# A two-layer kernel with routed experts: expert tiles interleaved with the batch pipeline

## Chip, core and metric

The kernel runs on one core of a Trainium2 chip. The metric is the device time of one execution in microseconds. Before the change the median of three runs is 1140.3 us (1140.16 to 1141.88).

## What is computed

x has 16 batches of 512 tokens with 256 features. Two layers are added to it, each on a normalized input.

```python
# layer 1
x_proj = clip(layer_norm(x_norm) @ W_in.T, -5, 5); x_ssm, gate = split(x_proj)   # 384 + 384
h = clip(h * decay + x_t * B * 0.1, -5, 5)          # a scan over the 512 tokens of a batch
y = clip(einsum('bid,id->bi', h, C), -5, 5)
out = clip(ys * tanh(gate) @ W_out.T, -5, 5)
x = x + layer_norm(out)
# layer 2, on layernorm(x), 8192 tokens
probs = softmax(x @ router_w.T); topk_w, sel = top_k(probs, 2)     # 2 of 8 experts
h = einsum('td,eid->tei', x, w1); y = h[512:] * silu(h[:512])
x = x + einsum('tei,ehi,te->th', y, w2, combine)
```

Only the two experts of a token are computed. The 16384 pairs of token and expert fill at most 71 tiles of 256 rows.

## The kernel before

It has two stages, one after the other. In the **batch stage** every engine runs the same `step` (SyncE line 424, GpSimd 529, ScalarE 596, VectorE 1041, TensorE 1168) 22 times. In one step seven batches are at seven different points: statistics (`STATS`), projection (`PROJECT`), scan, out-projection, residual, routing and placing, one step apart each (line 362). x̂, the normalized input, is split into two fp16 halves: TensorE turns it with an identity (line 1232), ScalarE writes the high half (644), TensorE subtracts it with `minus_id` (1244) and ScalarE writes the low half (653). 36 matmuls per batch project it (1164). VectorE scans (850) and multiplies by the gate (854). TensorE multiplies by W_out in fp32 (1180), POOL takes the inverse roots (523), ScalarE normalizes (593). Routing turns r (1190), multiplies it by the router (1200), and VectorE picks the two experts and their rows. POOL scatters the 512 rows twice by 8 indirect DMAs into `placed_rows` in HBM, sorted by expert (513). The first 8 steps also round one expert's w1 or w2 into fp16 halves each.

When all rows are placed, VectorE lists the tiles, SyncE pads the regions' ends (455), and the **tile stage** runs 71 tiles. A tile is read with a DMA transpose (465) and a small DMA of tokens and weights (469). TensorE computes `hidden` for half 0 and half 1 (24 matmuls of 256 columns each, line 1302 to 1305) and then `combined` of the tile before (24, line 1317 to 1321). ScalarE does silu (692) and the fp16 high half (700), VectorE the product (1101), the low half (1110) and the weighting (1120), POOL two adding scatters into the output (568), the second tile's only after the first's have landed.

Every engine runs its instructions in order, and waits on semaphores that the others raise. The register with a tile's expert is read by `value_load` on every engine (703, 1128, 1326), ahead of the waits of that tile.

## Time and profile before

| | us |
|---|---|
| median of three runs | 1140.3 |
| the profiled execution | 1140.98, its span 1139.2 |
| busy: TensorE, VectorE, GpSimd, ScalarE | 919.2, 697.0, 591.4, 460.8 |
| batch stage, up to the last scatter | about 0 to 542 |
| tile stage on TensorE | 558.5 to 1118.3 |

The page has the busy time of each engine over the whole span; the two stages have different limits, so the rows below take them apart. In an idle time the name behind the arrow is what ended it.

### The profile page before, as it was taken

The numbers are of one execution on the slowest core, as the hardware profiler recorded it, in microseconds if no ns is written. First come the engines' busy times: TensorE is split into PE (matmuls) and PEld (weight loads), VectorE is DVE, ScalarE is ACT, GpSimd is POOL, SyncE is SP. The second block draws the span as 40 slices with busy tenths as digits, with TensorE's granted clock in tenths as the row PEclk, the third lists the DMA queues.
The fourth block names the chain that finished last, engine by engine and source line by source line (L and its number), as shares of the span: only waits on it lengthen the run. The fifth ranks groups of instructions, "written<-read, shape, count | busy, mean of one in ns | idle before, by whom it ended". The sixth has DMA issues, their size and how long they took to land.

```text
span 1139.2 us, 23590 instructions
## 1 busy us (share of the span) xinstructions
PE 919.2 (81%) x6780; PEld 722.9 (63%) x6788; DVE 697.0 (61%) x1667; ACT 460.8 (40%) x771; POOL 591.4 (52%) x472
## 2 busy tenths in 40 slices
PE   2687877776777678422399999999999999999994
PEld 2344554444444445321288888888888888888883
DVE  3369999999899999764044444444444444444542
ACT  1666766665566565221132232322323223232231
POOL 1124488788878887886024343343433434333344
PEclk9898889899889998755699999999999999999998
DMA  4222243433333332222425454554545445554450
GB/s 130 64 90 93 93 133 111 127 116 115 112 123 124 115 115 75 82 90 97 128 30 71 59 74 64 71 69 62 70 66 70 66 65 73 67 70 69 67 72 2
DMA packets 157895, 96.57 MB, mean 85 GB/s; under 512 B 103392, under 2 KB 151392, under 8 KB 157792
## 3 DMA queue, kind: packets, MB, share of 16 engines
q1 hardware_dynamic: 131200, 60.97, 21.3%
q0 software_dynamic: 26592, 34.24, 17.8%
q8 instruction: 62, 1.02, 0.4%
q14 instruction: 41, 0.34, 0.1%
HBM read 31.50 MB, written 46.88 MB: 69 GB/s over the span
## 4 chain that ended last, share of the span: by engine, by line
PE 54%; DVE 21%; issue 9%; POOL 6%; ACT 6%; DMA 3%; SPq 1%; DVEq 1%; POOLq 0%; ACTq 0%
PE PO L1317 6%; PE PT L1302 6%; PE PT L1303 6%; PE PT L1305 6%; PE PG L1303 5%; PE PO L1321 5%; PE PG L1305 5%; PE PO L1319 5%; PE PG L1302 5%; DVE state L850 4%; POOL placed_rows L513 4%; DVE pick L1022 3%; PE PG L1164 2%; DVE stats L794 2%; POOL rstd L523 1%
## 5 line engine op out<-in xcount | busy, mean ns | idle before, releaser
L568 POOL DMA_INDIRECT out<-state,r x142 | 221.2, 1558 | 374.8 <-DVE state L1120 333.5
L1101 DVE SCALAR_TENSOR_TENSOR xs<-PT,up_scale,xs 128x512 f32<-128x512 f32 x71 | 53.3, 751 | 247.5 <-ACT xs L692 247.5
L513 POOL DMA_INDIRECT placed_rows<-rbuf,slot x128 | 176.6, 1380 | 41.9 <-issue 40.3
L692 ACT ACTIVATE xs<-PT,w_inv 128x512 f32<-128x512 f32 x71 | 48.8, 687 | 291.3 <-PE PT L1305 291.2
L523 POOL TENSOR_TENSOR rstd<-var,mhalf 128x4 f32<-128x4 f32 x48 | 76.7, 1597 | 99.0 <-DVE var L809 39.9
L1180 PE MATMUL PO<-wo,gate 128*128 128x256 f32 x384 | 103.6, 426 | 18.0 <-DVE o L959 17.7
L1180 PEld LDWEIGHTS PO<-wo,gate 128*128 128x128 f32 x384 | 83.2, 220 | 39.1 <-issue 16.9
L1101 DVE SCALAR_TENSOR_TENSOR xs<-PG,up_scale,xs 128x512 f32<-128x512 f32 x71 | 53.3, 751 | 75.5 <-ACT xs L692 75.5
L1110 DVE TENSOR_TENSOR gate<-xs,gate 128x512 f16<-128x512 f32 x142 | 96.8, 681 | 0.0
L1164 PE MATMUL PG<-xh_t,wih 128*128 128x512 f16 x192 | 64.3, 419 | 32.8 <-ACT xs L663 30.9
L1317 PE MATMUL PO<-w2h,gate 128*128 x568 | 88.7, 276 | 1.4 <-DVE gate L1110 1.4
L692 ACT ACTIVATE xs<-PG,w_inv 128x512 f32<-128x512 f32 x71 | 48.8, 688 | 94.3 <-PE PG L1305 94.3
L700 ACT CAST gate<-xs 128x512 f16<-128x512 f32 x142 | 86.3, 608 | 0.3 <-DVE xs L1101 0.3
L1321 PE MATMUL PO<-w2l,gate 128*128 x568 | 85.2, 273 | 0.0
L1319 PE MATMUL PO<-w2h,gate 128*128 x568 | 85.2, 273 | 0.0
L1120 DVE TENSOR_SCALAR state<-PO,r,y_inv 128x256 f32<-128x256 f32 x142 | 70.7, 539 | 7.4 <-issue 4.9
L1302 PE MATMUL PG<-xhat,w1h 128*128 128x256 f16 x280 | 68.7, 273 | 0.0
L1303 PE MATMUL PG<-xhat,w1h 128*128 128x256 f16 x280 | 68.7, 273 | 0.0
L1303 PE MATMUL PT<-xhat,w1h 128*128 128x256 f16 x280 | 68.7, 273 | 0.0
L1302 PE MATMUL PT<-xhat,w1h 128*128 128x256 f16 x280 | 68.7, 273 | 0.0
L1317 PEld LDWEIGHTS PO<-w2h,gate 128*128 128x128 f16 x568 | 54.9, 97 | 18.7 <-issue 1.9
L1232 PE MATMUL PT<-ident,xhat 128*128 128x128 f32 x128 | 19.9, 305 | 54.2 <-ACT xhat L593 38.6
(204 smaller groups left out, 2224.5 us busy)
## 6 DMA issues: line engine op xcount, KB each, us to landing
x_in<-x SPq DMA_DIRECT2D x16, 512.0 KB, 4.2
stage<-w_t SPq DMA_DIRECT2D x8, 1024.0 KB, 4.9
x_res<-x SPq DMA_DIRECT2D x16, 512.0 KB, 5.9
out<-x_res SPq DMA_DIRECT2D x16, 512.0 KB, 2.8
stage<-w_t SPq DMA_DIRECT2D x8, 512.0 KB, 5.1
placed_rows<-pad_row SPq DMA_DIRECT2D x9, 266.0 KB, 2.8
out<-state,r POOLq DMA_INDIRECT x142, 3.8
placed_rows<-rbuf,slot POOLq DMA_INDIRECT x128, 2.8
```

The lines of the kernel that those rows point to most:

```text
L513: pool.indirect_dma_start(out=placed, out_offset=bass.IndirectOffsetOnAxis(ap=slot[par][:, k, c:c + 1], axis=0), in_=rbuf[par][:, c, :], i ...
L568: pool.indirect_dma_start(out=out_rows, out_offset=bass.IndirectOffsetOnAxis(ap=tb_token[n][:, g, :], axis=0), in_=y_out[i][:, g, :], in_o ...
L692: act.activation(act_tile[i][:, cs, :], GA[h][:, :].rearrange("p (k q) -> p k q", k=2), ACT.Silu, scale=w1_inv[:, bass.ds(e, 1)].bitcast(F ...
L1101: dve.scalar_tensor_tensor(out=act_tile[i][:, cs, :], in0=UP[h][:, :].rearrange("p (k q) -> p k q", k=2), scalar=up_scale[:, bass.ds(e, 1) ...
L1110: dve.tensor_tensor(ytl[i][:, cs, :], act_tile[i][:, cs, :], yth[i][:, cs, :], ALU.subtract).then_inc(s_yl, 1)
L1180: ins = pe.matmul(PO[h][:, (c % 2) * D:(c % 2 + 1) * D], gate[par][:, k, c * P:(c + 1) * P], wo[:, k, :], start=(k == 0), stop=(k == NC - 1))
L1302: pe.matmul(out_ap, w1h[:, k, cols], xt[i][:, k, :], start=(k == 0), stop=False)
L1303: pe.matmul(out_ap, w1h[:, k, cols], xt[i][:, KD + k, :], start=False, stop=False)
L1305: ins = pe.matmul(out_ap, w1l[:, k, cols], xt[i][:, k, :], start=False, stop=(k == KD - 1))
L1317: pe.matmul(out_ap, yth[i][:, k, rows], w2_part(w2h, e)[:, k, :], start=(k == 0), stop=False)
L1319: pe.matmul(out_ap, ytl[i][:, k, rows], w2_part(w2h, e)[:, k, :], start=False, stop=False)
L1321: ins = pe.matmul(out_ap, yth[i][:, k, rows], w2_part(w2l, e)[:, k, :], start=False, stop=(k == KI - 1))
```

## The change

The tiles no longer wait for the last batch. The program is written out as 19 steps of 12 sections, in one order that all engines share. In step s, batch s is projected (`bp`), s-1 scanned and out-projected (`bs`), s-2 routed (`br`), s-3 placed (`bx`). `share` gives the sections their thirds of tiles: none in steps 0 to 4, 2 tiles in steps 5, 6 and 17, 4 tiles in steps 7 to 16 (one third in each section), 25 tiles in step 18. Thirds are `hidden` half 0, half 1, and `combined` of the tile before. Full tiles are listed after every second batch.

x̂ is written as an fp16 pair by ScalarE and VectorE and turned by four DMA transposes from SBUF to SBUF, issued by SyncE; the turns with identities are gone. x stays in four buffers `xb`, is loaded once, and the residual is added in it. The weighting of a tile's output moves from VectorE to ScalarE, with a small product on VectorE. Two experts are rounded in each of the steps 0 to 3. PSUM: the tiles rotate over four banks `HB`; out-projection and the turns of r share one bank `PU`. The expert register is read inside `gates` and `products`, behind their waits.

```diff
+    FULL = [max(0, TOP * L * (b + 1) // TT - (E - 1)) for b in range(NB)]
+    PASS_AT = [b for b in range(2, NB, 2)] + [NB - 1]
...
+    STEPS = NB + 3
+    per_step = [0] * 5 + [2, 2] + [4] * (NB - 6) + [2]
+    per_step.append(NT - sum(per_step))
...
+    def share(s, k):
+
+        n = 3 * per_step[s]
+        if s == STEPS - 1:
+            cut = [n * q // 40 for q in range(SECTIONS)] + [n]
+        else:
+            cut = [n * q // SECTIONS for q in range(SECTIONS + 1)]
+        return [divmod(3 * began[s] + t, 3) for t in range(cut[k], cut[k + 1])]
...
+        at = third_at[max(0, j - 2), 0]
+        earliest = (placed_by[j] + 3) * SECTIONS + 1
...
-        decay_row = sb("decay_row", [P, NC, L])
-        x_in = [sb(f"x_in{i}", [P, CT, D]) for i in range(2)]
-        x_res = [sb(f"x_res{i}", [P, CT, D]) for i in range(2)]
+        xb = [sb(f"xb{i}", [P, CT, D]) for i in range(NX)]
         xhat = sb("xhat", [P, CT, D])
-        xh_t = sb("xh_t", [P, KD, L], F16)
-        xl_t = sb("xl_t", [P, KD, L], F16)
...
+            def turn_x(b):
+                sp.wait_ge(s_xlo, b + 1)
+                if b >= 1:
+                    sp.wait_ge(s_proj, 2 * NC * b)
+                for c in range(CT):
+                    sp.dma_start_transpose(xT[:, :, c * P:(c + 1) * P], xpair[:, c, :]).then_inc(s_xT, 16)
...
                 if j >= XB:
                     sp.wait_ge(s_hid, 2 * (j - XB + 1))
                 at = sp.value_load(tile_row[0:1, j:j + 1], min_val=0, max_val=E * REGION)
@@ -466,101 +465,89 @@
                 if j >= TB:
                     sp.wait_ge(s_yout, j - TB + 1)
                     sp.wait_ge(s_add[(j - TB) % 2], 16 * NG * ((j - TB) // 2 + 1))
-                sp.dma_start(tb[n], placed[bass.ds(at, TT), D:D + E + 1]
+                sp.dma_start(tb_f[n][:].bitcast(I32), placed[bass.ds(at, TT), D:D + E + 1]
...
-            for j in range(NT):
-                load_tile(j)
+            for s in range(STEPS):
+                bp, bs, br, bx = stages(s)
+                for k in range(SECTIONS):
+                    if k == 0 and 2 <= s + 1 < NB:
+                        load_x(s + 1)
+                    if k == 3 and br is not None:
+                        store_out(br)
+                    if k == 4 and bp is not None:
+                        turn_x(bp)
...
+                    for j in load_after.get(s * SECTIONS + k, ()):
+                        load_tile(j)
...
+                    if k == 0 and bx is not None:
+                        scatter(bx, 3, 3)
+                    if k == 1 and bx is not None:
+                        scatter(bx, 6, 2)
+                    if k == 2 and bp is not None:
+                        roots(bp, 0, s_a_var, s_a_rstd, s_xhat)
+                    if k == 3 and br is not None:
+                        roots(br, 2, s_r_var, s_r_rstd, s_r)
+                    if k == 6 and bs is not None:
+                        roots(bs, 1, s_c_var, s_c_rstd, s_norm)
+                    if k == 7 and bs is not None:
+                        gain(bs)
+                    if k == 10 and bp is not None:
+                        add_bias(bp)
+                    if k == 11 and br is not None:
+                        scatter(br, 0, 3)
+                    for j, third in share(s, k):
+                        if third == 2 and j >= 2:
+                            add(j - 2)
+            for j in range(NT - 2, NT):
                 add(j)
 
...
+            def gates(j, h):
+                cs = slice(2 * h, 2 * h + 2)
                 act.wait_ge(s_hid, 2 * j + h + 1)
-                if j >= 2:
-                    act.wait_ge(s_yl, 2 * (j - 2) + h + 1)
-                act.activation(act_tile[i][:, cs, :], GA[h][:, :].rearrange("p (k q) -> p k q", k=2), ACT.Silu,
-                               scale=w1_inv[:, bass.ds(e, 1)].bitcast(F32)).then_inc(s_silu, 1)
...
+            def weighted(j):
+                i = j % 2
+                act.wait_ge(s_mo, j + 1)
+                act.wait_ge(s_weigh, j + 1)
+                if j >= 2:
+                    act.wait_ge(s_add[i], 16 * NG * (j // 2))
+                for g in range(NG):
+                    ins = act.activation(y_out[i][:, g, :], out_bank(j)[:, g * D:(g + 1) * D], ACT.Copy,
+                                         scale=out_scale[i][:, g, :])
+                ins.then_inc(s_yout, 1)
...
+                        if third == 0:
+                            act.wait_ge(s_tiles, listed(j))
+                            if j >= 2:
+                                weighted(j - 2)
+                            gates(j, 0)
+                        elif third == 1:
+                            y_high(j, 0)
+                            gates(j, 1)
+                        else:
+                            y_high(j, 1)
...
+            def products(j, h):
+                cs = slice(2 * h, 2 * h + 2)
+                dve.wait_ge(s_silu, 2 * j + h + 1)
+                dve.scalar_tensor_tensor(out=act_tile[:, cs, :], in0=up_bank(j, h)[:, :].rearrange("p (k q) -> p k q", k=2),
+                                         scalar=up_scale[:, bass.ds(expert(j), 1)].bitcast(F32), in1=act_tile[:, cs, :],
+                                         op0=ALU.mult, op1=ALU.mult).then_inc(s_y, 1)
...
+                    if k == 0 and bs is not None:
+                        clipped(bs)
+                    if k == 1 and bs is not None:
+                        scan(bs)
+                    if k == 2:
+                        if bs is not None:
+                            gated(bs)
+                        if bp:
+                            input_stats(bp)
...
+                    if k == 2 and bs is not None:
+                        unproject(bs, 0)
+                    if k == 4 and bs is not None:
+                        unproject(bs, 1)
+                    if k in (6, 7) and br is not None:
+                        turn_r(br, k - 6)
+                    if k == 8 and br is not None:
+                        router(br)
+                    if k == 10 and br is not None:
+                        ranks(br)
+                    if k >= 6 and bp is not None:
+                        project(bp, k - 6)
...
+                        if third < 2:
+                            hidden(j, third, expert(j))
+                        elif j >= 1:
+                            combined(j - 1, expert(j - 1))
```

The order of the instructions, first on SyncE. Before, in a step of the batch stage (x_in is batch x, x_res the copy for the residual):

```order
L391 DMA x_in<-x 128x4x256
L417 DMA stage<-w_t 128x2x1024
L434 DMA x_res<-x 128x4x256
L438 DMA out<-x_res 128x4x256
L391 DMA x_in<-x 128x4x256
L422 DMA stage<-w_t 128x4x256
L434 DMA x_res<-x 128x4x256
L438 DMA out<-x_res 128x4x256
```

After, in a step with four tiles, from the output of a batch to the turn of the next one (stage is now the buffer of a tile's turned rows, tb its tokens and weights, xT the turned x̂):

```order
L437 DMA out<-xb 128x4x256
L463 TENSOR_LOAD tile_row
L463 ISA x2
L464 ISA
L464 DMA_TRANSPOSE stage<-placed_rows 128x4x256
L468 ISA
L468 DMA tb<-placed_rows 128x2x9
L433 DMA_TRANSPOSE xT<-xpair 128x4x128 x4
```

The four turns of x̂ stand behind a tile's two loads, of which the second waits for the output adds of the tile four earlier.

VectorE, in a step before: the statistics of the coming batch, then the scan's clips.

```order
L983 BN_AGGR mv<-stats 128x2 x4
L991 TENSOR_SCALAR var<-mv 128x4
L794 BN_STATS stats<-x_in 128x6 x4
L797 BN_AGGR mv<-stats 128x2 x4
L809 TENSOR_SCALAR var<-mv 128x4
L931 SCALAR_TENSOR_TENSOR w2l<-stage,w_scale,w2h 128x4x256
L841 TENSOR_SCALAR xs<-xs 128x1536
L843 TENSOR_SCALAR gate<-gate 128x1536
```

After, from the scan on (stage_0 is the tile's activations; L1022 the low half, L1015 the product, L851 the gate, L738 to L749 the statistics of the coming batch, L857 the residual):

```order
L846 SCALAR_TENSOR_TENSOR xs<-dec,xs 128x512 x3
L844 UNCONDITIONAL_BRANCH
L1022 TENSOR_TENSOR stage<-stage_0,stage 128x512
L1010 TENSOR_LOAD tile_e
L1010 ISA x2
L1015 ISA
L1015 SCALAR_TENSOR_TENSOR stage_0<-HB,up_scale,stage_0 128x512
L851 TENSOR_TENSOR gate<-xs,gate 128x1536
L738 BN_STATS stats<-xb 128x6 x4
L741 BN_AGGR mv<-stats 128x2 x4
L749 TENSOR_SCALAR var<-mv 128x4
L1022 TENSOR_TENSOR stage<-stage_0,stage 128x512
```

The statistics of the batch that this same step projects have moved from before the scan to behind the gate.

TensorE, in a step before (L1180 out-projection, L1232 turn of x̂, L1190 turn of r):

```order
L1180 MATMUL PO<-wo,gate 128x256 x6
L1232 MATMUL PT<-ident,xhat 128x128 x8
L1207 MATMUL PM<-mask,upper 128x40
L1210 MATMUL PM<-mask,onesb 128x32
L1210 MATMUL PM<-mask,onesb 128x24
L1210 MATMUL PM<-mask,onesb 128x16
L1210 MATMUL PM<-mask,onesb 128x8
L1190 MATMUL PR<-ident,r 128x128 x4
L1244 MATMUL PT<-xh_t,minus_id 128x512 x2
L1180 MATMUL PO<-wo,gate 128x256 x6
L1190 MATMUL PR<-ident,r 128x128 x4
L1259 MATMUL PT<-squares,onesf 128x1
```

After, in the middle of a step with four tiles (L1220 to L1224 a tile's third `combined`, L1128 the turn of r, L1161 to L1164 the first projection):

```order
L1222 MATMUL HB<-w2h,stage 128x256 x4
L1224 MATMUL HB<-w2l,stage 128x256 x4
L1128 MATMUL PU<-ident,r 128x128 x4
L1161 MATMUL PG<-xT,wih 128x512
L1162 MATMUL PG<-xT,wih 128x512
L1161 MATMUL PG<-xT,wih 128x512
L1162 MATMUL PG<-xT,wih 128x512
L1164 MATMUL PG<-xT,wil 128x512 x2
L1229 TENSOR_LOAD tile_e
L1229 ISA x2
```

The turns of x̂ are gone, and each projection stands between two thirds of tiles.

## Rows read from the trace of the kernel before

**Rows 1.** Windows of the two stages (us, busy time and count by engine, PEclk, DMA share, GB/s).

```profile
563.00:1112.00 549.00, 548.21 (x4988) 481.74 (x4987) 254.46 (x413) 167.88 (x280) 208.77 (x134) 1.00 0.49 66
...
44.00:520.00 476.00, 334.71 (x1587) 213.52 (x1593) 410.79 (x1139) 275.28 (x465) 348.14 (x283) 0.86 0.32 106
```

**Rows 2.** Chain that ended last: first and last TensorE rows of the tile stage (start us, us).

```profile
558.51 0.39 PE PT L1302
...
1118.10 0.23 PE PG L1305 x2
```

**Rows 3.** Chain, batch stage: TensorE's pieces of a batch, and the end of W_in's rounding.

```profile
22.77 1.83 DVE wil L781
...
74.32 2.59 PE PO L1180 x12
...
77.02 2.62 PE PG L1164 x12
...
124.06 1.69 PE PM L1200 x16
...
224.03 1.09 PE PT L1232 x8
```

**Rows 4.** Groups by form, 230 to 346 us (count | busy, mean ns of one | idle).

```profile
L523 POOL TENSOR_TENSOR rstd<-var,mhalf 128x4 f32<-128x4 f32 x12 | 19.3, 1606 | 6.5 <-DVE var L869 5.6 <-DVE var L991 0.7
...
L850 DVE TENSOR_TENSOR_SCAN state<-decay_row,xs 128x1536 f32<-128x1536 f32 x4 | 13.4, 3358 | 1.3 <-DVE gate L843 1.3
...
L663 ACT ACTIVATE xs<-PG,pbias,wi_inv 128x512 f32<-128x512 f32 x12 | 9.3, 772 | 18.5 <-PE PG L1164 18.5
...
L593 ACT ACTIVATE xhat<-x_in,nmr,rstd 128x256 f32<-128x256 f32 x16 | 8.2, 589 | 0.0
...
L854 DVE TENSOR_TENSOR gate<-state,gate 128x1536 f32<-128x1536 f32 x4 | 7.0, 1759 | 0.3
...
L794 DVE BATCH_NORM_STATS2 stats<-x_in 128x6 f32<-128x256 f32 x16 | 5.6, 414 | 1.1 <-issue 1.1
...
L885 DVE SCALAR_TENSOR_TENSOR w1l<-stage,w_scale,w1h 128x2048 f32 x2 | 4.7, 2340 | 0.0
```

**Rows 5.** Groups by form, 600 to 1100 us, the tile stage.

```profile
L568 POOL DMA_INDIRECT out<-state,r x127 | 197.8, 1557 | 306.9 <-DVE state L1120 272.1 <-issue 34.9
...
L1101 DVE SCALAR_TENSOR_TENSOR xs<-PT,up_scale,xs 128x512 f32<-128x512 f32 x63 | 47.3, 751 | 195.2 <-ACT xs L692 195.2
...
L692 ACT ACTIVATE xs<-PT,w_inv 128x512 f32<-128x512 f32 x63 | 43.3, 687 | 263.9 <-PE PT L1305 263.9
```

**Rows 6.** Line 1128: a register read from SBUF on VectorE (ns min/median/max).

```profile
L1128 DVEq TENSOR_LOAD <-tile_e x142: 296/303/324, 535.6 to 1121.8; - x142
...
L1128 DVEq FUSED_REGOPS  x142: 183/190/205, 535.9 to 1122.1; - x142
```

**Rows 7.** An output add's issue to landing: chain at the end; page section 6.

```profile
1124.10 2.72 DMA out<-state,r
...
out<-state,r POOLq DMA_INDIRECT x142, 3.8
```

**Rows 8.** Who waited for whom, SyncE's queue: line, us in total, times, longest.

```profile
SPq L468 <- DMA out<-state,r: 363.3, 67, 21.7
```

**Rows 9.** A tile's DMA transpose: in the chain, and its issue times on SyncE's queue.

```profile
555.12 3.26 DMA xh_t<-placed_rows
...
L465 SPq DMA_TRANSPOSE xh_t<-placed_rows x18: 1255/1306/2435, 555.1 to 1089.7; - x18
```

**Rows 10.** Timeline of ScalarE, 560 to 566 us: a table load.

```profile
563.71 1.28 ACT L692 ACT_TABLE_LOAD   x1 [38.54 <-PE PT L1305]
```

**Rows 11.** Windows of 2 us around a TensorE gap: idle, then the granted clock.

```profile
288.00:290.00 2.00, 0.00 (x0) 0.00 (x0) 1.93 (x9) 0.90 (x1) 1.92 (x3) 1.00 0.50 176
...
298.00:300.00 2.00, 2.00 (x7) 0.62 (x6) 1.86 (x10) 0.00 (x0) 0.81 (x1) 0.50 0.57 202
```

More of the change, by code:

```diff
@@ L407, in _ @@
+            load_w1(0)
+            load_w2(0)
+            load_x(1)
+            load_w2(1)
             sp.wait_ge(s_padset, 2)
@@ L1287, in _ @@
-            pe.wait_ge(s_w2_l, E)
-            pe.wait_ge(s_tiles, 3)
+                else:
+                    pe.wait_ge(s_o, 2 * b + 1)
+                for c in range(2 * h, 2 * h + 2):
+                    for k in range(NC):
+                        ins = pe.matmul(PU[:, (c % 2) * D:(c % 2 + 1) * D],
+                                        gate[b % 2][:, k, c * P:(c + 1) * P], wo[:, k, :],
+                                        start=(k == 0), stop=(k == NC - 1))
+                    ins.then_inc(s_omm, 1)
```

1225 lines of the change are left out of this document (553 added, 672 removed).

## The prediction, made before the changed kernel ran

> **What bounds the kernel now.** I read the windows of the two stages first: they show two kernels in one. In the tile stage TensorE is busy 548.2 of 549 us at full clock, all others under half; in the batch stage VectorE is busy 410.8 of 476 us and TensorE 334.7, at a mean clock of 0.86 [rows 1]. The chain that ended last says the same: in the tile stage it runs from matmul to matmul, from 558.5 to 1118.3 us [rows 2], so a tile costs 559.8 / 71 = 7.89 us of TensorE, a third of it (24 matmuls) 2.63. Behind it stand 20.9 us to the end of the span at 1139.2, and 1.8 more to the run's 1140.98.
>
> **What the change could give.** TensorE's own work for a batch at full clock: projection 3 x 2.62, out-projection 2 x 2.59, the two turns of r together 1.1 (as eight turns of x̂ take), the router 1.7 [rows 3], ranks some 0.4: 16.3 us. A step with four tiles is then 31.6 + 16.3 = 47.8 us of TensorE. If TensorE set the pace, ten such steps would hold what now costs ten batch steps of 29.0 us (116 us hold four scans, [rows 4]) and 40 tiles of 7.89, or 606 us, in 478. The turns with identities and VectorE's weighting go. That gain needs the other engines to bring each step's inputs in time, and here the change adds waits. I follow one step, taking t = 0 at the end of the last projection matmul of the step before.
>
> **VectorE's part.** ScalarE empties the bank at 0.9 (0.77, [rows 4], and 0.1 of signalling), VectorE makes tile work of the last section and two clips until 4.1, and then stands in front of the first product of the new tile. TensorE has yet to run `combined` and `hidden`, 2 x 2.63 = 5.3. Silu takes 0.69, the product 0.75 [rows 5]. Both now read the expert register behind their wait: 0.30 + 0.19 and gaps, 0.65 each [rows 6]; before, this read stood ahead of the wait and was hidden. So the product ends at 8.2, the scan (3.36 + 0.3 for the branch) at 11.9, another tile's third at 13.3, the gate (1.76) at 15.1 [rows 4]. TensorE has run out at 2.6 + 2 x 2.6 = 7.9 and stands before the out-projection until 15.1: 7.2 us idle, with all tile thirds behind it in its queue. A cycle through this wait alone lasts 15.1 + 2.6 + 2.6 (unprojection) + 4 x 2.63 (sections 2 to 5) and 23.7 for the second half: five thirds 13.2, projections 7.9, router 1.7, one turn and ranks 0.9. That is 54.5 us.
>
> **The turn of x̂.** The statistics of the batch that the same step projects now stand behind the gate: 4 x 0.41 and aggregates, 2.5, to 17.6; POOL's roots 1.61 and two short products, 2.4, to 20.0; ScalarE's four pieces at 0.52 apart and the fp16 copy of all four, estimated at 1.1, to 23.2 [rows 4]. VectorE has the low half by about 26.5. But SyncE is not there. It stands at the small load of tile d (section 3), which waits for the adds of the tile four earlier, and POOL issues these only behind the roots: add c' from 20.0 to 23.4 (1.56 + 0.3 + 1.56), roots of the residual to 25.8, add d' with its second issue at 27.8 [rows 4, 5]. An add lands 2.7 to 3.8 us after its issue starts [rows 7], so at 30.5 to 31.6. That SyncE waits for adds is no guess: it did so for 363.3 us in 67 places in the tile stage [rows 8], where nothing stood behind it that was needed soon. Now the turns of x̂ do. They start at 31.6 at the latest. Four of them: the trace has no turn from SBUF to SBUF, only a tile's turn from HBM, twice as large, issued in 1.25 to 1.31 and landed 3.26 after its start, 1.9 behind its issue [rows 9]. Below, I take 0.6 per issue (half the size), 2.4 + 1.9; above, 1.25, 5.0 + 1.9; the queue could also take them one behind another at 3.26, 13. I take the middle of the first two, 5.6: 37.2. TensorE reached the first projection at 15.1 + 15.8 = 30.9, so a second idle of 6.3.
>
> The rule of the Trainium skill, DMA: Bandwidth & Descriptors, "Rules for kernel authors", is to issue a DMA early, compute, and wait late. It speaks against this place in the queue: section 4 to section 6 leaves two thirds of a tile, 5.3 us, less than the turns take by my middle value. The trace has neither case.
>
> **The second half** of the step takes 23.7. Each idle of 6 to 7 us costs clock: in the trace TensorE is idle at 288 to 290 at full clock and runs at half clock at 298 to 300 [rows 11]. I take 3.6 us at half clock behind each gap, 1.8 us lost; the one behind the first gap is covered by the second wait, the other counts. Choosing the experts is now near the path too: Exp and Silu stand in different tables, and with tiles in every step ScalarE loads a table twice per step, 1.28 us each [rows 10]. With one load ahead of Exp, the choice (some 3.5 us of short operations) ends about when TensorE reaches the ranks; together with the list of tiles every second step I take 1.3 us per step. Sum: 37.2 + 23.7 + 1.8 + 1.3 = **64 us per step** where 47.8 would do, and where 59 would be even with the present kernel.
>
> The Trainium skill, ScalarE: Activation LUTs, "What ACT_TABLE_LOAD costs", states 1283 ns for the load, which the trace has, and a drain of about 1380 ns with it, which the trace does not show (ScalarE had been idle 38.5 us before its one load). By that rule each step would take up to 1.4 us more on the path of the choice, and the total would be some 13 us higher.
>
> **Steps without tiles.** The same walk without thirds: evict 0.9, clips 1.9, scan 3.7, gate 1.8, statistics 2.5, roots 2.4, normalizing 3.2, low half 1.2, turns 5.6 to 6, second half 7.9 + 3 and some 3.5 for waiting on the choice: 38 us, where a step takes 29.0 now. The reason is that a batch went through seven steps and now through four. In steps 0 to 3 two experts are rounded (VectorE 2.34 for one w1 alone, [rows 4], plus scales, bounds and w2, 8 per expert): 45 us for steps 2 and 3, 40 for step 1 (no routing yet). W_in's rounding ends at 24.6 [rows 3]; step 0, with two experts ahead of its projections, ends at about 50. These are estimates, 5 us either way each. Steps 5 and 6 with two tiles: 38 + 3 thirds (7.9) + 1 = 47, and 50 in step 6, where the first add blocks SyncE.
>
> **The sum.** To the end of step 4: 50 + 40 + 45 + 45 + 38 = 218. Steps 5 and 6: 97. Nine steps (7 to 15) of 64: 576. Step 16, without a projection: 13 thirds (one left over) 34.2, out-projection 5.2, turns, router and ranks 3.3, the idle 7.2, clock 1.8: 52. Step 17, bound by the chain residual, roots, normalizing, router, choice: 27. Step 18: 25 tiles at 7.89, less the last `combined`, 194.6; nothing shared binds there, since VectorE needs four operations of at most 0.75 and three register reads of 0.65 per tile, 5 us, and the pads (8 short DMAs) lie beside seven listed tiles. End 20.9. Span: 218 + 97 + 576 + 52 + 27 + 194.6 + 20.9 = 1185.5; outside it 1.8: 1187.3. The profiled run lies 0.7 above the median, so **1187 us**, 4% above 1140.3.
>
> **Rivals.**
> 1. TensorE sets the step, about 50 us (1.5 over its work). For it: it was never starved in the tile stage, and tiles are always at hand. Against it: the two waits above stand in its own in-order queue ahead of the thirds. 9 x 14 us less, and 10 in the early steps: 1050. Not slower than before; it decides as soon as x̂ lands by 25 and the gate by 9.
> 2. Only the out-projection's wait remains, because SyncE is not held (adds end earlier) or the turns are quick: 55 to 57 us. 9 x 8 less: about 1112. For it: POOL may reach its adds before the roots, if ScalarE weights early. Against: the order on POOL is fixed.
> 3. Between, 58.5 to 59.5: no change, 1140.
> 4. The four turns run one behind another at 3.26: 7.4 us more per step in 16 steps, partly hidden: 1250. For it: turns share one path; against: in the tile stage a turn of twice the size never delayed TensorE.
>
> **Chances.** Forecast 0.55; rival 1 0.14, rival 2 0.15, rival 3 0.05, rival 4 0.11. Slower by over 0.2% (about what can be told from no change here): 0.55 + 0.11 = 0.66, less 0.01 of its lower tail, 0.65. Same 0.05. Faster 0.30. The forecast's own range is 1150 to 1225 (steps of 60 to 68). For 8 in 10 I leave out most of rival 1 below, and the far end of rival 4 above: 1070 to 1245.
>
> **What would show it.** Right: in windows of a step in the middle, TensorE is idle twice, once before the out-projection (released by VectorE's gate) and once before the first projection (released by a DMA into xT); SyncE's queue has waits for the adds right before the turns; steps repeat at about 64 us; the clock falls behind the gaps. Wrong: xT lands before TensorE needs it, or the steps repeat at 48 to 52. The tile rate in step 18 should be 7.89 still; if it is not, the banks or the register reads bind, which I exclude. The turns' issue and landing decide between 2 and 4.

## The result, and where the time went

The changed kernel takes 1292.8 us (median of four runs, 1290.4 to 1297.2) against 1140.4 for the kernel before in the same session: a ratio of 1.134, 95% interval 1.130 to 1.137. I had forecast 1187 with a range to 1245. Slower was right; the size was not, 13.4% instead of 4%, and the time lies outside the range.

The busy rows of the page of the kernel after (us, share of the span, instructions), and the granted TensorE clock in 40 slices of 32 us:

```profile
PE 938.9 (73%) x6625; PEld 731.3 (57%) x6628; DVE 688.4 (53%) x1746; ACT 544.4 (42%) x875; POOL 565.7 (44%) x470
...
PEclk9886776778889888888979798988888989999998
```

Of these engines only ScalarE has much more to do than before (919, 697, 591 and 461 us in the table ahead of the change); its 83 us more are mainly the weighting of the outputs (67) and 26 more table loads (33), less the copies of the turned x̂. TensorE was busy 81% of a span of 1139 and is now busy 73% of 1289. So 130 of the 149 us of new span are idle time of TensorE, and it lies between tiles, not in them. I measure a step from the start of one batch's last projection matmuls to that of the next batch's. These points, read to 0.3 us, stand at 53.6, 94.5, 147.0, 199.1, 240.4, 305.0 and 357.0 us for steps 0 to 6, and at 969.8 for step 15. The nine steps with four tiles (7 to 15) so take 612.8 us, 68.1 each. Their windows, all nine and one of them cut at its waits (columns: stretch, length, then busy time and count of PE, PEld, DVE, ACT, POOL, granted clock, DMA share, GB/s):

```profile
357.00:969.80 612.80, 470.06 (x3395) 368.70 (x3393) 348.69 (x876) 266.48 (x441) 303.59 (x244) 0.88 0.36 70
...
705.80:713.80 8.00, 0.20 (x2) 0.00 (x0) 7.57 (x9) 1.92 (x3) 5.53 (x5) 0.66 0.77 197
713.80:719.00 5.20, 5.18 (x14) 4.08 (x15) 5.06 (x16) 1.13 (x3) 2.46 (x4) 0.54 0.00 0
...
733.60:738.10 4.50, 0.07 (x1) 0.00 (x0) 3.05 (x10) 0.59 (x1) 2.35 (x3) 0.73 0.39 88
738.10:742.40 4.30, 4.28 (x15) 2.14 (x16) 0.00 (x0) 1.50 (x3) 0.00 (x0) 0.50 0.29 61
```

There are two holes of 8.0 and 4.5 us in which TensorE does nothing, and behind each a stretch at half clock (0.54 and 0.50). TensorE is busy 52.2 us a step, where 47.8 of work at full clock was worked out from [rows 1, 3]; the difference is about what the two stretches at half clock lose (2.6 and 2.15). What ends the holes, from TensorE's timeline of that step (start, length, instruction, idle time before it and its releaser), t = 0 of my walk lying at 698.0:

```profile
713.82 5.22 PE L1116 MATMUL PU<-wo,gate 128*128 128x256 f32 x12 [7.83 <-DVE gate L851]
733.04 0.63 PE L1128 MATMUL PU<-ident,r 128*128 128x128 f32 x4 [0.93 <-issue]
738.12 0.61 PE L1161 MATMUL PG<-xT,wih 128*128 128x512 f16 x1 [4.45 <-DMA xT<-xpair]
...
760.60 0.19 PE L1143 MATMUL PM<-mask,upper 128*128 128x40 bf16 x1 [2.36 <-DVE mask L956]
```

The out-projection waits for the gate, the projection for the turns of x̂, the ranks for the choice. The twelve matmuls of the first row take 5.22 us, and 2.59 in the kernel before [rows 3]. Over the whole run TensorE's table of waits (us in total, times, longest) begins:

```profile
PE PU L1116 <- DVE gate L851: 108.9, 16, 8.4
PE PG L1161 <- DMA xT<-xpair: 65.7, 14, 7.8
PE PM L1143 <- DVE mask L956: 48.9, 16, 8.8
PE HB L1173 <- ACT w1l L608: 31.8, 8, 9.0
PE HB L1205 <- DMA stage<-placed_rows: 25.3, 3, 15.3
```

Why x̂ comes late is to be read on SyncE and GpSimd. GpSimd's timeline of this step, a tile's two adds, and then SyncE's:

```profile
724.94 1.61 POOL L555 DMA_INDIRECT out<-stage,tb  x1 [1.43 <-DMA out<-stage,tb]
726.85 1.56 POOL L555 DMA_INDIRECT out<-stage,tb  x1 [0.30 <-issue]
...
731.37 0.38 SPq L468 DMA_DIRECT2D tb<-placed_rows  x1
731.85 5.12 SPq L433 DMA_TRANSPOSE xT<-xpair  x4
```

SyncE stood at the small load of a tile until both adds had landed, and the four turns followed 0.1 us behind it, 1.28 us each in issue. In the kernel before the same wait was harmless [rows 8]; now SyncE's table begins with `SPq L467 <- DMA out<-stage,tb`, 542.4 us in 59 times, and x̂ hangs on it.

### The profile page after: what moved, and what is told of

The parts are those of the page before. It is cut to its first block, busy times and chain, and to the rows that moved or that the text cites. A ratio compares the mean times of both kernels' runs of the same rounds, so it can differ in the third digit from the quotient of the medians.

```text
span 1288.6 us, 23511 instructions
## 1 busy us (share of the span) xinstructions
PE 938.9 (73%) x6625; PEld 731.3 (57%) x6628; DVE 688.4 (53%) x1746; ACT 544.4 (42%) x875; POOL 565.7 (44%) x470
## 4 chain that ended last, share of the span: by engine, by line
PE 36%; DVE 16%; issue 14%; DMA 11%; POOL 8%; ACT 6%; SPq 5%; DVEq 3%; ACTq 1%; POOLq 0%
DMA out<-stage,tb 8%; PE HB L1205 6%; PE HB L1206 6%; PE HB L1208 5%; SPq L433 3%; PE PG L1161 3%; DVE stage L1022 3%; PE PG L1162 3%; PE PG L1164 3%; DVE xs L846 3%; POOL out L555 2%; POOL placed_rows L521 2%; DMA xT<-xpair 2%; PE HB L1220 2%; PE HB L1222 2%
## 5 line engine op out<-in xcount | busy, mean ns | idle before, releaser
L1015 DVE SCALAR_TENSOR_TENSOR stage<-HB,up_scale,stage 128x512 f32<-128x512 f32 x142 | 106.4, 749 | 391.6 <-ACT stage L670 292.3
L1205 PE MATMUL HB<-stage,w1h 128*128 128x256 f16 x1136 | 289.2, 280 | 28.6 <-DMA stage<-placed_rows 25.3
L555 POOL DMA_INDIRECT out<-stage,tb x142 | 234.6, 1652 | 166.4 <-ACT stage L687 91.0
L1206 PE MATMUL HB<-stage,w1h 128*128 128x256 f16 x1136 | 288.4, 280 | 0.0
L1208 PE MATMUL HB<-stage,w1l 128*128 128x256 f16 x1136 | 222.3, 278 | 0.0
L1116 PE MATMUL PU<-wo,gate 128*128 128x256 f32 x384 | 131.0, 511 | 119.4 <-DVE gate L851 108.9
L1022 DVE TENSOR_TENSOR stage<-stage,stage 128x512 f16<-128x512 f32 x142 | 141.3, 995 | 70.5 <-ACT stage L678 68.8
L1205 PEld LDWEIGHTS HB<-stage,w1h 128*128 x1136 | 114.6, 101 | 51.9 <-issue 33.0
L1161 PE MATMUL PG<-xT,wih 128*128 128x512 f16 x192 | 85.2, 444 | 71.4 <-DMA xT<-xpair 65.7
L1206 PEld LDWEIGHTS HB<-stage,w1h 128*128 x1136 | 114.3, 101 | 22.4 <-issue 2.8
L1208 PEld LDWEIGHTS HB<-stage,w1l 128*128 x1136 | 113.7, 100 | 15.6
L1220 PE MATMUL HB<-w2h,stage 128*128 x568 | 86.3, 274 | 2.7 <-DVE stage L1022 2.7
L1222 PE MATMUL HB<-w2h,stage 128*128 x568 | 85.4, 273 | 0.0
L1224 PE MATMUL HB<-w2l,stage 128*128 x568 | 85.2, 273 | 0.0
L1162 PE MATMUL PG<-xT,wih 128*128 128x512 f16 x192 | 85.0, 443 | 0.0
```

The costliest lines, as they stand in the source:

```text
L555: pool.indirect_dma_start(out=out_rows, out_offset=bass.IndirectOffsetOnAxis(ap=tb_token[n][:, g, :], axis=0), in_=y_out[i][:, g, :], in_o ...
L1015: dve.scalar_tensor_tensor(out=act_tile[:, cs, :], in0=up_bank(j, h)[:, :].rearrange("p (k q) -> p k q", k=2), scalar=up_scale[:, bass.ds( ...
L1022: dve.tensor_tensor(ytl[j % 2][:, cs, :], act_tile[:, cs, :], yth[j % 2][:, cs, :], ALU.subtract).then_inc(s_yl, 1)
L1116: ins = pe.matmul(PU[:, (c % 2) * D:(c % 2 + 1) * D], gate[b % 2][:, k, c * P:(c + 1) * P], wo[:, k, :], start=(k == 0), stop=(k == NC - 1))
L1161: pe.matmul(bank[:, :], wih[:, k, cols], xT[:, k, :], start=(k == 0), stop=False)
L1162: pe.matmul(bank[:, :], wih[:, k, cols], xT[:, KD + k, :], start=False, stop=False)
```

## Experiments

All changed kernels are timed against the kernel before; ratios are given where a step rests on them. "Steps of" so many us is the mean over steps 7 to 15.

**1. The turns ahead of the tile loads in SyncE's queue.**

```
-                    if k == 4 and bp is not None:
+                    if k == 3 and bp is not None:
                         turn_x(bp)
```

> SyncE issues the four turns of x-hat in section 3, ahead of that section's tile loads, instead of behind them in section 4. Theory (in a step SyncE is held by the small load that waits for the adds, but x-hat's low half is ready only 2.4 us before it is free): turns start 2.4 us earlier, the wait of TensorE for xT falls from 4.5 to about 2.1 us, steps 7 to 15 take 65.7 us instead of 68.1, total about 1292.8 - 25 = 1265 to 1272. Rival A (the place in SyncE's queue is the whole trouble): the wait vanishes, 7 us per step, 1225. Rival B (only TensorE's wait for the gate counts): no change, 1290 to 1295.

Measured: 1269.9 us (1264.1 to 1272.0), steps of 66.0, six of them about 64.8. TensorE's wait for xT fell from 65.7 to 45.0 us in all. So SyncE's stand at the tile load costs 23 us, and no more, because x̂ itself is ready only 2.4 us before SyncE is.

**2. x̂ early, the turns left where they were.** Statistics to section 0 behind the clips, roots to section 0, normalizing to section 1, low half to section 2 behind the gate.

```
                         clipped(bs)
+                    if k == 0 and bp:
+                        input_stats(bp)
...
-                    if k == 3 and bp is not None:
+                    if k == 1 and bp is not None:
                         normed_x(bp)
```

> x-hat is made earlier: its statistics stand behind the clips in section 0 (VectorE idles 3.1 us there), POOL's roots at the start of section 0, normalizing in section 1, the low half right behind the gate; the turns stay in section 4 of SyncE's queue. x-hat is then ready about 14 us earlier. Theory (SyncE stands at the small tile load until the adds land): the turns still start behind that load; it comes free only 1 to 3 us earlier because POOL has its roots behind it: 66 us per step, total 1255 to 1280, a part of it from steps 0 to 4, where no tile load is in the way. Rival (the chain that makes x-hat sets the turns, not SyncE's queue): the turns go with it, the second wait vanishes, 61 to 62 us per step, total 1200 to 1215.

Measured: 1286.9 us (1285.6 to 1291.1), 6 less, less than I had expected. Steps of 68.1 as before: with x̂ some 14 us earlier the turns start only 1 to 2 us earlier (32.2 to 33.3 us into five of the steps, 33.9 to 35.2 in the kernel after the change), and the step loses that again in its second half. The rival (the chain that makes x̂ sets the turns) falls. The statistics ahead of the first product also lengthened the wait for the gate, from 108.9 to 131.7 us in all.

**3. Both.**

> Both of the above: x-hat early and the turns ahead of the tile loads of section 3. Theory: xT lands some 12 us before TensorE can use it; the second wait (4.5 us) and half of its half-clock stretch (2 us) go: steps of 61 to 62 us, total about 1292.8 - 9*6.5 - 25 (steps 1 to 6) = 1205 to 1215. Still behind the kernel of before, because the first wait (7.8 us for the gate, 2.6 us of half clock behind it) stands. Rival (VectorE's or another chain then takes the place of xT): 65 us per step, 1250.

Measured: 1243.7 us (1238.3 to 1245.4), steps of 63.3, five of them about 61.7. Alone the two edits gave 23 and 6 us, together 49: two conditions of one event, of which the later counts. TensorE's waits now:

```profile
PE PU L1116 <- DVE gate L851: 132.3, 16, 13.1
PE PM L1143 <- DVE mask L956: 49.3, 16, 8.8
...
PE PG L1161 <- DMA xT<-xpair: 7.4, 1, 7.4
```

The wait for xT is gone but for one at the start. SyncE still holds x̂, which is ready at 17.7 us and turned from about 25 to 27, but nothing waits for it any more. Five of the nine steps are as I expected, the total is not, by 29 us: four steps take 64 to 67, and steps 1 to 6, for which I had counted 25 us, gained 0.6, since other waits set them (numbers 8 to 10).

**4. The out-projection two sections later**, on the kernel after the change: five thirds of tiles stand ahead of it instead of three.

```
-                    if k == 2 and bs is not None:
+                    if k == 4 and bs is not None:
                         unproject(bs, 0)
-                    if k == 4 and bs is not None:
+                    if k == 5 and bs is not None:
                         unproject(bs, 1)
```

> TensorE's out-projection (and the clip behind its first half) two sections later: five thirds of tiles instead of three stand ahead of it, so that its wait for the gate falls from 7.8 to about 2.6 us. Nothing else moves. Theory (xT's landing at 40.1 us into the step sets it): TensorE has the 5 us back only to wait longer for xT, steps stay at 66 to 68.1 us, total 1278 to 1295. Rival (the first wait sets the step): 61 us per step, total about 1225.

Measured: 1286.0 us (1284.7 to 1288.1), steps of 68.4. The wait for the gate fell from 108.9 to 37.9 us, and the steps won nothing; the 7 us less lie behind step 15. As the theory has it, the first projection still begins when xT has landed, at 40.7 to 41.9 us into five of the steps (40.3 to 41.5 before the edit). But TensorE did not spend the time in front of xT (67.4 us in all, 65.7 before), as I had said; it spent it ahead of that, in front of VectorE's clip (30.8 instead of 10.5) and of a row that I noted too late:

```profile
PE HB L1205 <- DMA stage<-placed_rows: 76.0, 7, 14.8
```

TensorE now arrived too early at a tile whose rows were not there yet (25.3 us before).

**5. No tile in the steps.** `per_step` is zero in all steps but the last.

> No tile in any step: all 71 tiles behind the batch pipeline (one table of counts changed in the kernel after the change). It prices the four-stage pipeline alone and the interleaving. Theory (a step without tiles is a chain through all engines, 41 us in step 4): 242 us to the end of step 4, 11 steps of 41, the last two 57, 71 tiles at 7.86 and 22 behind: 242 + 451 + 57 + 558 + 22 = 1330, so the interleaving itself gains some 35 us and the re-cut pipeline loses 190. Rival (a step without tiles takes 29 us as in the kernel before, and it is the tiles in the steps that cost): 242 + 319 + 57 + 558 + 22 = 1200.

Measured: 1338.7 us (1337.6 to 1339.4). Its windows, steps 5 to 15 and the tiles behind them:

```profile
243.30:697.40 454.10, 245.18 (x979) 145.50 (x979) 265.17 (x823) 153.00 (x253) 233.65 (x210) 0.75 0.20 63
762.90:1320.60 557.70, 552.63 (x5017) 492.98 (x5018) 220.63 (x351) 233.90 (x418) 215.80 (x140) 0.99 0.50 70
```

A step without a tile takes 41.3 us, where a batch took 29.0 before: VectorE is busy 58% of it, TensorE 54% at a clock of 0.75, so no engine bounds it. That the chain through all of them does is worked out here; number 10, which takes x̂ out of this chain, brings steps without a tile to 34.2. A tile costs 7.86 us of TensorE either way. The four-stage pipeline, with all else that the change moved, so costs some 200 us, and laying tiles into it gives 46 back (1338.7 to 1292.8); I had expected 190 and 35. This is the largest single finding on the change.

**6 and 7. One wait after the other.** Number 6 is number 3 with the edit of number 4. Number 7 adds to it scan and gate directly behind the clips, ahead of the first product:

```
                         clipped(bs)
-                    if k == 0 and bp:
-                        input_stats(bp)
-                    if k == 1 and bs is not None:
                         scan(bs)
...
+                        gated(bs)
+                    if k == 1 and bp:
+                        input_stats(bp)
```

> On top of x-hat early and its turns ahead (1243.7 us, steps of 61.8): the out-projection two sections later, the edit that alone gave 7 us. Theory (with the second wait gone, the gate's wait of 8 to 10 us sets the step): the edit is now worth 5 to 7 us per step, steps of 55 to 57, total 1185 to 1200. Rival (it is worth as little as alone, because VectorE's row of work sets the step): 1235.

> On top of that: scan and gate stand in VectorE's section 0 right behind the clips, ahead of the first product of the new tile; the statistics of x, POOL's roots, normalizing and the low half one section later than in the run before. Theory (the gate then ends at about 10.5 us into the step, ahead of TensorE, which reaches the out-projection at 13): no wait for the gate, no half clock in the step, steps of 51 to 53, total 1145 to 1170. Rival (another wait takes its place, the mask or xT): 56 us, 1190.

Measured: 1236.3 us (1235.3 to 1240.7) and 1245.7 (1244.6 to 1246.7). Both theories missed, by 36 and 76 us at least; number 6 came out at its rival's 1235. In number 6 the steps take 57.7 to 61.7 us where no list of tiles is made and 64.5 to 67.7 where one is, every second step; number 7 is slower than number 6. The first two rows of TensorE's waits in number 7 tell why:

```profile
PE HB L1202 <- DMA stage<-placed_rows: 101.2, 8, 21.3
PE PU L1113 <- DVE o L923: 63.3, 11, 10.5
```

The wait for the gate had gone down to 21.8 us, but two others, hidden behind it so far, stood at once in its place: that for the first tile of a new list, whose rows GpSimd scatters in three portions with adds and roots between them, and that of the out-projection's second half for VectorE's clip of the first.

**8 and 9. The end of a step, and later tiles.** Number 8: the choice of experts ahead of the rounding of w1 and w2 on VectorE, ranks and slots one section later, the tiles of step 5 in its second half. Number 9: two tiles fewer before the end.

```
-                    if k == 10 and br is not None:
+                    if k == 11 and br is not None:
                         ranks(br)
...
-    per_step = [0] * 5 + [2, 2] + [4] * (NB - 6) + [2]
+    per_step = [0] * 6 + [2] + [4] * (NB - 6) + [2]
```

> On top of that, the end of a step: the choice of experts ahead of the rounding of w1 and w2 on VectorE, ranks, slots and list one section later (behind projection 4 and a tile third), and the two tiles of step 5 in its sections 6 to 11, where their rows have landed. Theory: the waits for the mask (2.4 us per step, 8.8 in steps 1 to 3) and the 15 to 20 us in front of the first tile go: 9*2 + 25 + 15 = some 45 us less, 1100 to 1130, faster than the kernel before. Rival (VectorE's order in the weight steps sets them, and the first tile's wait is only moved): 15 us less, 1140 to 1150.

> On top of the run before (1231.3 us; its steps take 60 or 66 us in turn): two tiles fewer ahead of the end, one table of counts. No tile in step 5, two in step 6, four in steps 7 to 16 as before, 27 instead of 25 in the last step; so the first tile of each list of two batches is wanted two tiles (21 us) later. Theory (every second step TensorE stands 17 us in front of a tile whose rows POOL has not yet scattered): the wait goes and the steps with a list take 58 to 60 us like the others; steps 5 and 6 are 15 us shorter, the end 16 longer: 1231 - 5*7 = about 1190 to 1200. Rival (the scattered rows are late by more than that, or SyncE is held for them and something else is late): steps of 66 stay, 1225 to 1235.

Measured: 1231.3 us (1228.5 to 1234.1) and 1203.7 (1202.8 to 1204.0). Number 8 did in steps 2, 3 and 5 what it should (55.3, 54.8 and 62.2 us in number 7 became 47.6, 50.0 and 48.6), but its steps 7 to 15 still took 60 and 66 in turn, so I had the total wrong by 100 us. GpSimd's timeline in one of the long steps, and what SyncE and TensorE do after it:

```profile
591.42 1.02 POOL L523 DMA_INDIRECT placed_rows<-rbuf,slot  x1 [9.21 <-DVE rbuf L979]
...
597.15 2.06 POOL L557 DMA_INDIRECT out<-stage,tb  x1 [0.30 <-issue]
...
608.79 0.97 POOL L523 DMA_INDIRECT placed_rows<-rbuf,slot  x1 [0.30 <-issue]
...
612.08 1.26 SPq L466 DMA_TRANSPOSE stage<-placed_rows  x1
...
616.17 0.39 PE L1204 MATMUL HB<-stage,w1h 128*128 128x256 f16 x1 [17.50 <-DMA stage<-placed_rows]
```

The eight scatters of a batch run from 591.4 to 609.8 with adds and roots between; only then can SyncE load the tile (612.1). Number 9 asks for each new tile two tiles later and the long steps are gone: all nine take 60.9 to 61.7, together 20 of the 27.6 us won. The wait for scattered rows, 94.2 us in all in number 8, is down to one of 6.3, so that cause is settled; steps and total ended 1 and 4 us above what I had expected.

**10 and 11. x̂ a step ahead, and the last two waits.** Number 10 makes x̂ of a batch in the second half of the step before, so that its turns are SyncE's first work in the step, and lets GpSimd add the bias in section 6. Number 11 puts scan and gate behind the first product again, and ScalarE's normalizing of the residual a section later.

```
+                    if k == 6 and s + 1 < NB:
+                        input_stats(s + 1)
...
-                    if k == 3 and bp is not None:
+                    if k == (0 if bp else 4) and bp is not None:
                         turn_x(bp)
...
+                    if k == 1 and bs is not None:
                         scan(bs)
                         gated(bs)
...
-                    if k == 4 and br is not None:
+                    if k == 5 and br is not None:
                         normed_r(br)
```

> On top of that: x-hat of a batch is made in the second half of the step before its projection (statistics and roots in section 6, normalizing in 9, the low half in 10), so that SyncE issues its turns first in the step; and POOL adds bias to x in section 6 instead of 10, away from the choice. The first half of the step is then left to clips, scan, gate, residual and tiles. Theory (the first half is bound by the round trips VectorE - POOL - ScalarE, in which tile operations stand behind normalizing): steps of 51 to 54, total 1110 to 1140, even with or ahead of the kernel before. Rival (the same work in the second half delays choice and tiles there just as much): 58 us, 1185.

> On top of the run before (1150.2 us, steps of 58), two places in the order: scan and gate behind the first product of section 0 instead of ahead of it (TensorE stood 5.2 us in front of that product), and ScalarE's normalizing of the residual in section 5 instead of 4 (VectorE stood 5.5 us and TensorE 2.9 us behind it). Theory (these are the two waits left in a step, and each is a place in an in-order queue, not work): steps of 50 to 52, total 1085 to 1110, faster than the kernel before by 3 to 5%. Rival (the gate's wait comes back as the product's goes): 56 us, 1130 to 1140.

Number 10 measured 1150.2 us (1146.1 to 1159.5), 53 less, ratio 1.009 (1.006 to 1.013), with steps of 58.1. The total lies between theory and rival, and the steps are the rival's: they give 29 of the gain, and 25 lie ahead of step 7, which I had not counted. How much of it is x̂ and how much the moved addition was not taken apart. A step had two holes left:

```profile
424.87 0.39 PE L1208 MATMUL HB<-stage,w1h 128*128 128x256 f16 x1 [5.21 <-DVE stage L1019]
442.98 1.09 PE L1131 MATMUL PU<-ident,r 128*128 128x128 f32 x4 [2.90 <-issue]
```

Both are places in a queue: the product stood behind scan and gate, and the clip that frees the bank for the turn of r stood on VectorE behind a tile operation whose input ScalarE had not made, because ScalarE stood in front of the residual's roots. Number 11 moves these two: 1103.0 us (1099.4 to 1104.0), steps of 54.0, ratio 0.967 (0.966 to 0.969). Its total is within what I had expected, its steps are 2 us above. It is faster than the kernel before.

**12 and 13. The expert number read ahead of the wait**, in the kernel after the change and in number 11.

```
+                e = expert(j)
                 act.wait_ge(s_hid, 2 * j + h + 1)
...
+                e = expert(j)
                 dve.wait_ge(s_silu, 2 * j + h + 1)
```

> The kernel after the change with one edit alone: ScalarE's Silu and VectorE's product read the tile's expert number from memory ahead of their wait for the bank instead of behind it (some 0.6 us for each of 8 products and 8 Silus in a step). Theory (two such reads lie on the chain to the gate and one or two in that of the tile operations that VectorE serves before it): 1 to 2 us per step, total 1270 to 1283. Rival (all other waits cover them): no change, 1290 to 1295.

> The fastest version so far (1103.0 us) with the expert number read ahead of the waits of Silu and product. Theory (TensorE now waits little, the reads are covered in the steps): 2 to 6 us less, 1097 to 1101. Rival (the reads cost in the steps as they did in the kernel after the change): 12 us less, 1091.

Measured: 1280.2 us (1279.0 to 1282.1), 12.7 less, and 1086.2 (1084.5 to 1086.6), 16.8 less. Number 12's total is within my range, but by luck: I had placed 1 to 2 us in each step, and the nine steps gained 3 together. The wait for the gate fell from 108.9 to 95.4 us and that for xT rose from 65.7 to 82.1. Of the 10 us by which its profiled span is shorter, 5 lie before the end of step 15 and 5 to 6 behind it. In number 11, where little waits, I had expected the reads to be covered; they are not, and the gain is above even the rival's 12. Number 13 is the best version: ratio 0.952 (0.949 to 0.955), 52 us under the kernel before in the same session. Its nine steps:

```profile
282.20:762.30 480.10, 442.50 (x3395) 356.60 (x3394) 324.07 (x860) 262.97 (x439) 298.98 (x238) 0.97 0.48 89
```

They hold the same 3395 matmuls as those of the kernel after the change in 480 us instead of 613, 53.3 a step, with TensorE busy 92% of the time at a clock of 0.97.

**14 and 15. What stands before the mask.** In the kernel after the change VectorE's small subtraction for a tile, mostly 0.69 us, takes 3.56 while GpSimd adds the bias (these rows, VectorE and GpSimd at the same time). Number 14 moves GpSimd's operation from section 10 to 6. Number 15 has Identity in place of Exp, so it leaves the softmax out and its weights are wrong; it has 2 table loads instead of 28.

```profile
754.61 3.56 DVE L1022 TENSOR_TENSOR stage<-stage,stage 128x512 f16<-128x512 f32 x1 [1.77 <-ACT stage L678]
...
754.66 2.95 POOL L542 TENSOR_TENSOR xb<-xb,bout 128x1024 f32<-128x1024 f32 x1
```

```
-                    if k == 10 and bp is not None:
+                    if k == 6 and bp is not None:
                         add_bias(bp)
...
-            act.activation(ex[:, :, :], lg[:, :, :], ACT.Exp, scale=1.0 / X_SCALE)
+            act.activation(ex[:, :, :], lg[:, :, :], ACT.Identity, scale=0.01 / X_SCALE,
+                           bias=onesf[:, 0:1])
```

> The kernel after the change with one edit alone: POOL adds the output bias to x in section 6 instead of 10, away from the choice. VectorE's tile operation there (3.56 us, 0.69 elsewhere) should fall to 0.7. Theory (VectorE is late with the mask because of it, and TensorE with the ranks, 2.4 us): 2 to 3 us per step, total 1262 to 1278. Rival (the choice waits for Exp and its table load, not for VectorE): no change, 1288 to 1295.

> The kernel after the change without Exp: Identity of 1 + 0.01 times the logit stands in its place, which keeps the order of the experts but leaves the softmax out, so that ScalarE loads no other table in a step. Theory (Exp's load and its drain lie on the way to the mask and Silu's load on the way of the next tile): the load ahead of Exp is 1.28 us, the one ahead of Silu partly hidden: 1 to 2.5 us per step, total 1265 to 1283. Rival (VectorE's 3.56 us cover the load of Exp): no change, 1288 to 1295.

Measured: 1267.9 us (1266.9 to 1272.3), 25 less, and 1287.2 (1282.6 to 1289.9), 5.6 less. Number 14's wait for the mask fell from 48.9 to 22.5 us:

```profile
PE PM L1143 <- DVE mask L956: 22.5, 7, 6.7
```

All nine slow subtractions beside the addition are gone, and the nine steps take 15 us less, 1.7 each where I had expected 2 to 3; the total is in my range because steps 2 and 3, where the addition runs beside the rounding of weights, gave another 6. So moving the addition gave 25 us.

Number 15 prices no table load by itself. Its steps 7 to 15 took 68.0, as the rival has it, although the subtraction beside the addition is fast in it too (mean 813 ns, as in number 14, instead of 995). The addition had only met another operation, VectorE's small multiplication of the probabilities, which takes 0.19 us elsewhere and 2.9 in each of the nine steps:

```profile
754.88 2.90 DVE L945 TENSOR_TENSOR prob<-ex,mx 128x32 f32<-128x32 f32 x1
...
754.77 2.95 POOL L542 TENSOR_TENSOR xb<-xb,bout 128x1024 f32<-128x1024 f32 x1
```

So the choice was nearly as late as before. Leaving the loads out gave 5.6 us while the addition stands there; what it would give with the addition moved was not run.

## Why the prediction was wrong in size

The median lies 105.8 us above the forecast. The profiled span is 1288.6 where I had summed 1185.5, so 103.1 lie in its steps and 2.7 outside. By the steps of the forecast:

| | forecast | measured | more |
|---|---|---|---|
| steps 0 to 4 | 218 | 240.4 | 22 |
| steps 5 and 6 | 97 | 116.6 | 20 |
| steps 7 to 15 | 576 | 612.8 | 37 |
| step 16 to the end of the span | 294.5 | 318.8 | 24 |

**What held.** The two holes, their places and releasers were there as told: out-projection released by the gate at 15.8 (15.1 in my walk), projection released by the DMA into xT, SyncE's queue held by the adds right before the turns. Experiments 1 to 4 show this as cause, with the gate as the wait that a step without the second hole would have. The tile rate in step 18 is 7.86 (7.89). Rivals 1, 2 and 3 fell; rival 4 did not occur, since the four turns were issued 1.28 us apart and the last landed 1.2 us behind its issue. Number 3 issues the turns earlier, the wait for xT falls from 65.7 to 7.4 us and the time by 49. This agrees with the rule on issuing a DMA early and waiting late (the Trainium skill, DMA: Bandwidth & Descriptors, "Rules for kernel authors").

**The term for a four-tile step** was 64 and measured 68.1. The turns start at 33.9 instead of 31.6 (1.1 from GpSimd, whose second add began at 28.9; 0.7 because SyncE came free 4.5 us after that, where I had 2.7 to 3.8 from [rows 7]; 0.5 for SyncE's own small load, which I had left out), and four of them take 6.3 to TensorE's first matmul, where I took 5.6 between the two bounds from [rows 9]: the upper one was the right one for the issue. The second half then took 27.9 (26.8 forecast): 2.4 in front of the ranks, where I had 1.3 for choice and list together, and 2.15 of half clock, where I had 1.8, a figure that no row of mine stood behind. Experiment 14 shows what I did not see: VectorE's operations ahead of the choice stand while GpSimd's addition runs.

**The terms that I had estimated without a row** failed most: 66 of the 103 us lie outside steps 7 to 15. Step 5 took 64.6 instead of 47: 15.3 us of it TensorE stands in front of the first tile, whose rows are scattered only at the start of this very step. I had followed the loads of later tiles and not that of the first:

```profile
256.59 0.39 PE L1205 MATMUL HB<-stage,w1h 128*128 128x256 f16 x1 [15.28 <-DMA stage<-placed_rows]
```

Steps 2 and 3 took 52.5 and 52.1 instead of 45. In the chain of waits of step 2 the choice of experts stands on VectorE behind the rounding of two weights, and TensorE's last projections behind the ranks:

```profile
134.50 2.66 DVE w1l L892
137.17 3.28 DVE w2l L908
...
142.63 0.20 DVE mask L956
142.88 0.22 PE PM L1143
```

I had added up VectorE's work there and not followed its order; number 8 turned the order round and won 5 to 8 us in each. GpSimd's addition had a part in it too: it runs beside the rounding of w2 there, which takes 3.28 us, and number 14, which moved it (1.27), won 2.6 and 3.4.

**The end.** Steps 16 and 17 took 88 us instead of 79, with 6.9 us in front of the turn of r in step 17. Step 18 and the end took 231 instead of 215.5, though I had it bound by TensorE alone. The eight short DMAs of the pads "beside seven listed tiles" were not covered: TensorE waits 6.6 us for the first tile behind them, and earlier 2.6 for a bank that ScalarE empties late, because it stood 4.0 us until output adds had landed. With the half clock behind these waits three tiles take 12.3, 14.8 and 9.8 us instead of 7.86, 13 us together:

```profile
1083.63 0.28 PE L1205 MATMUL HB<-stage,w1h 128*128 128x256 f16 x1 [2.62 <-ACT stage L687]
...
1127.57 0.39 PE L1205 MATMUL HB<-stage,w1h 128*128 128x256 f16 x1 [6.55 <-DMA stage<-placed_rows]
```

**The table loads.** The rule of the Trainium skill that I weighed (ScalarE: Activation LUTs, "What ACT_TABLE_LOAD costs") adds a drain of about 1380 ns to each load. Here the load starts 0.01 us behind the operation ahead of it and Exp 0.02 us behind the load:

```profile
751.75 0.78 ACT L659 ACTIVATE xs<-PG,pbias,wi_inv 128x512 f32<-128x512 f32 x1 [1.69 <-PE PG L1164]
752.54 1.28 ACT L650 ACT_TABLE_LOAD   x1
753.84 0.23 ACT L650 ACTIVATE ex<-lg 128x32 f32<-128x32 f32 x1
```

No drain is to be seen at any of the nine loads in steps 7 to 15, and number 15, which leaves 26 loads out, gave 5.6 us, not 13 or more. What the loads would cost with GpSimd's addition out of the way stays open.

**The range** failed for one reason above all: I gave each estimate for the steps without tiles 5 us either way as if their errors were independent. They all erred to one side, because each was a sum of work along one path, and each step had one more wait that no sum of work shows. What is not settled is how the 37 us of steps 7 to 15 divide. In these steps numbers 1, 12 and 14 gave 19, 3 and 15 us alone (23, 13 and 25 in all); whether they overlap is open, as they were not run together on the kernel after the change.

## To carry to other kernels

Interleaving two kinds of work in one program order pays only as far as each in-order queue asks for every input after it is there; walk one period of the schedule on every queue, GpSimd's and the DMA issuer's too, and look for the operation that stands behind a wait it has nothing to do with. Waits hide each other: cutting the largest in the table alone gave 0.5%, and each one removed brought out another, until the moves of number 13 together had turned 13% slower into 5% faster with the same matmuls; so read the table of waits again after each. Price the pipeline without the interleaved work first: here it had lost 200 us before any tile was laid into it.

## What the hardware showed that I had not expected

- A 128x512 subtraction of two SBUF operands on VectorE took 0.69 us alone, 2.44 beside GpSimd's 2.35 us multiplication and 3.56 beside its 2.95 us addition, both of 128x1024: each time it ended 0.55 us after GpSimd's. A 128x32 multiplication of 0.19 us took 2.9 beside the same addition, so VectorE stood and was not merely slower. Moving one GpSimd operation gave 2%. The Trainium skill (GPSIMD Engine Reference, "Specifications") names VectorE operations with two SBUF inputs among those that contend with GpSimd; the trace agrees.
- A register read from memory behind a semaphore wait costs some 0.6 us on VectorE and ScalarE each time ([rows 6] had it once), and moving 284 of them ahead of their waits gave 13 and 17 us with no other change.
- A DMA transpose of 128x512 in fp16 from SBUF to SBUF takes 1.28 us of its queue, as much as a tile's from HBM twice its size [rows 9], and lands 2.4 us after its start.
- TensorE ran at half clock behind an idle time of 8.0 us and of 4.5 us for 5.2 and 4.3 us. Behind the 2.4 us in front of the ranks of the same step it kept its full clock (128x512 matmuls of 0.38 us there, 0.61 and 0.63 behind the second hole).
